# A normed attention layer whose outputs, not its probabilities, are multiplied by the inverse sums

### What is the reference?

```python
xn = x * rsqrt(mean(x * x, axis=-1, keepdims=True) + 1e-5) * norm_w
q = (xn @ wq).reshape(B, T, 16, 8)
k = (cond @ wk).reshape(B, S, 4, 8)
v = (cond @ wv).reshape(B, S, 4, 8)
scores = jnp.einsum('btgrd,bsgd->bgrts', q.reshape(B, T, 4, 4, 8), k) / sqrt(8)
attn = softmax(scores, axis=-1)
out = jnp.einsum('bgrts,bsgd->btgrd', attn, v).reshape(B, T, 128)
return x + out @ wo
```

### What was edited?

In the normed layer:

- the queries and keys are split into a rounded high part and the rest (VectorE makes the rests of the queries, GpSimd the key blocks of the rests), and a tile's scores are three products of rounded parts on each half of the rows;
- GpSimd no longer multiplies the probabilities. It adds the first and second half of each head's 77 exponentials into a buffer `pairs` of 39 columns a head, and VectorE sums that;
- TensorE transposes the exponentials as they are. ScalarE widens the inverse sums of a batch to 8 channels a head, TensorE transposes them, ScalarE copies them to SBUF, and VectorE multiplies the layer's outputs with them, where ScalarE copied the outputs before;
- the sums of squares come from TensorE's transposes of `x` and ScalarE's square with a running sum, in place of a square and products with a column of ones;
- maximum and shift read the scores as two halves of eight heads.

Some buffers have other places, and the four order tables are new throughout, in all layers.

```diff
+IN_PAIRS = (NORMED,)
+NORMED_HALF = HK // 2
+NORMED_AT = (0, 3 * 512 - NORMED_HALF)
...
             def group_scores(l, t):
...
-                for step, (half, at, n) in enumerate(((0, 512, 104), (1, 1024, 208), (0, 0, 512), (1, 616, 408))):
-                    rows = slice(HDIM * half, HDIM * half + HDIM)
-                    keys = group_keys[place(b) // 2][rows, place(b) % 2, at - 2 * GK * half:at - 2 * GK * half + n]
-                    if step == 3:
-                        pe.wait_ge(s_first, t + 1)
-                    mm = nc.tensor.matmul(ps[:, at // 512, at % 512:at % 512 + n], queries[rows, b, j * P:(j + 1) * P],
-                                          keys, start=True, stop=True)
-                    if step == 0:
-                        mm.then_inc(s_first, 1)
+                passes = ((xT_hi, keys), (xT_hi, low_keys), (xT_lo, keys))
+                rest_of_half = 2 * GK - 512
+                def product(half, step, bank, to, at, n):
+                    rows = slice(HDIM * half, HDIM * half + HDIM)
+                    x_, keys_ = passes[step]
+                    return nc.tensor.matmul(ps[:, bank, to:to + n], x_[rows, b, cols], keys_[rows, at:at + n],
+                                            start=(step == 0), stop=(step == 2))
+                product(0, 0, 1, 0, 512, rest_of_half)
+                product(1, 0, 2, 0, rest_of_half, 512)
+                product(0, 1, 1, 0, 512, rest_of_half)
+                product(0, 2, 1, 0, 512, rest_of_half).then_inc(s_first, 1)
+                product(0, 0, 0, 0, 0, 512)
+                product(1, 1, 2, 0, rest_of_half, 512)
+                product(0, 1, 0, 0, 0, 512)
+                product(1, 2, 2, 0, rest_of_half, 512)
+                product(0, 2, 0, 0, 0, 512).then_inc(s_half_scores, 1)
+                pe.wait_ge(s_first, t + 1)
+                for step in range(3):
+                    mm = product(1, step, 1, 512 - rest_of_half, 0, rest_of_half)
                 mm.then_inc(s_scores, 1)
...
             def turn(l, n):
                 if not end:
-                    pe.wait_ge(s_prob, l * TILES + t + 1)
+                    if l == NORMED:
+                        pe.wait_ge(s_exp, l * TILES + t + 1)
+                    else:
+                        pe.wait_ge(s_prob, nth("sum", l, t) - (TILES if l > NORMED else 0))
...
+            def turn_inverses(l, b):
+                bank = take("recs", l, b)
+                pe.wait_ge(s_wide, b + 1)
+                for j in range(TPB):
+                    mm = nc.tensor.transpose(ps[:, bank, j * P:(j + 1) * P], rec_normed[:, j].rearrange("p h d -> p (h d)"),
+                                             ident_sb)
+                mm.then_inc(s_full, 1)
...
             def sums(l, g):
-                    mm = nc.tensor.matmul(ps[:, bank, j:j + 1], xsq[:, j * P:(j + 1) * P], ones[:], start=True, stop=True)
+                    mm = nc.tensor.transpose(ps[:, bank, j * C:(j + 1) * C], xT[:, g, j * P:(j + 1) * P], ident_sb)
...
+            def widen_inverses(l, b):
+                act.wait_ge(s_rec, nth("sum", l, TPB * b + TPB - 1))
+                if b >= 1:
+                    act.wait_ge(s_full, FULL["recs", l, b - 1, 0])
+                wide = rec_of_head[:, b % 2].unsqueeze(3).to_broadcast([P, TPB, HEADS, NORMED_HDIM])
+                nc.scalar.copy(rec_normed[:], wide).then_inc(s_wide, 1)
...
+                nc.scalar.copy(group_out[:, b % 2], ps[:, bank]).then_inc(s_act, 1)
...
-                nc.scalar.copy(sumsq[:, TPB * g:TPB * (g + 1)], ps[:, bank, 0:TPB]).then_inc(s_act, 1)
+                for j in range(TPB):
+                    last = nc.scalar.activation(ps[:, bank, j * C:(j + 1) * C], ps[:, bank, j * C:(j + 1) * C], ACT.Square,
+                                                accum_out=sumsq[:, TPB * g + j:TPB * g + j + 1])
+                last.then_inc(s_act, 1)
...
+            def split_queries(l, b):
+                bank = slot_banks("newx", l, b)
+                dve.wait_ge(s_act, BY_ACT["newx", l, b, 0])
+                nc.vector.tensor_tensor(xT_lo[:, b], ps[:, bank], xT_hi[:, b].bitcast(F32), ALU.subtract).then_inc(s_dve, 1)
...
             def denominators(l, t):
                 dve.wait_ge(s_exp, n + 1)
-                nc.vector.tensor_reduce(tot[:, t % RING], by_head(prob[:, t % RING]), AX.X, ALU.add).then_inc(s_sum, 1)
+                numbers, to = by_head(prob[:, t % RING]), rec[:, t % RING]
+                if l in IN_PAIRS:
+                    dve.wait_ge(s_pairs, nth("sum", l, t) - TILES)
+                    numbers = pairs[:]
...
+                nc.vector.tensor_reduce(tot[:, t % RING], numbers, AX.X, ALU.add).then_inc(s_sum, 1)
...
+            def group_outputs(l, b):
+                dve.wait_ge(s_act, BY_ACT["recs", l, b, 0])
+                dve.wait_ge(s_group, b + 1)
+                nc.vector.tensor_tensor(group_out[:, b % 2], ps[:, OUT_BANK], group_out[:, b % 2], ALU.mult).then_inc(s_kept, 1)
...
+            def low_blocks(l, b):
+                if b == 0:
+                    pool.wait_ge(s_dve, BY_DVE["k", l, 0, 0])
+                pool.wait_ge(s_resid, nth("residual", l - 1, b))
...
+            def add_pairs(l, t):
+                n = l * TILES + t
+                pool.wait_ge(s_exp, n + 1)
+                if n >= 1:
+                    pool.wait_ge(s_sum, n)
+                of_head, half = by_head(prob[:, t % RING]), KEYS // 2
+                nc.gpsimd.tensor_tensor(pairs[:, :, 0:half], of_head[:, :, 0:half], of_head[:, :, half:2 * half], ALU.add)
+                nc.gpsimd.tensor_copy(pairs[:, :, half:], of_head[:, :, 2 * half:]).then_inc(s_pairs, 1)
...
             def normalise(l, t):
-                if l == NORMED:
-                    nc.gpsimd.tensor_tensor(by_head(prob[:, t % RING]), by_head(prob[:, t % RING]),
-                                            rec[:, t % RING].unsqueeze(2).to_broadcast([P, HEADS, KEYS]),
-                                            ALU.mult).then_inc(s_prob, 1)
-                    return
```

More of the change, by code:

```diff
@@ new lines @@
+turn0.16 out0.8 out0.9 out0.10 scores0.12 out0.11 turn0.17 turn0.18 turn0.19 scores0.13 sums1.0 out0.12 newx0.0
+out0.13 out0.14 scores0.14 turn0.20 turn0.21 out0.15 turn0.22 turn0.23 scores0.15 turn0.24 turn0.25 out0.16 out0.17
+turn0.26 turn0.27 scores1.0 out0.18 out0.19 out0.20 scores1.1 turn0.28 vw1.0 out0.21 out0.22 turn0.29 scores1.2 vw1.1
+turn0.30 newx0.1 sums1.1 scores1.3 turn0.31 out0.23 vw1.2 turn1.0 scores1.4 turn1.1 out0.24 out0.25 out0.26 turn1.2
+scores1.5 turn1.3 turn1.4 turn1.5 out0.27 turn1.6 scores1.6 newx0.2 out0.28 out0.29 sums1.2 scores1.7 turn1.7 out0.30
@@ new lines @@
+out0.31 recs1.0 turn1.8 scores1.8 turn1.9 turn1.10 o1.0 o1.1 o1.2 scores1.9 turn1.11 turn1.12 newx0.3 proj1.0
+scores1.10 turn1.13 turn1.14 turn1.15 vw1.3 turn1.16 turn1.17 scores1.11 sums1.3 k2.0 o1.3 scores1.12 o1.4 o1.5
+recs1.1 turn1.18 turn1.19 scores1.13 turn1.20 turn1.21 proj1.1 turn1.22 scores1.14 turn1.23 turn1.24 m2.0 k2.1
+scores1.15 k2.2 k2.3 o1.6 m2.1 m2.2 o1.7 m2.3 m2.4 m2.5 m2.6 o1.8 m2.7 v2.0 scores2.0 turn1.25 turn1.26 v2.1 recs1.2
+scores2.1 turn1.27 turn1.28 turn1.29 turn1.30 turn1.31 scores2.2 v2.2 v2.3 scores2.3 recs1.3 o1.9 proj1.2 turn2.0
@@ new lines @@
+scores2.4 turn2.1 turn2.2 others2.0 o1.10 o1.11 scores2.5 turn2.3 turn2.4 vw2.0 vw2.1 proj1.3 scores2.6 turn2.5
+turn2.6 vw2.2 vw2.3 scores2.7 turn2.7 turn2.8 turn2.9 out2.0 out2.1 out2.2 scores2.8 out2.3 turned2.0 turn2.10
+scores2.9 turn2.11 turn2.12 turn2.13 out2.4 out2.5 scores2.10 out2.6 out2.7 turn2.14 turn2.15 scores2.11 out2.8 out2.9
+out2.10 turn2.16 turn2.17 scores2.12 out2.11 out2.12 out2.13 scores2.13 turn2.18 turn2.19 out2.14 out2.15 turn2.20
+scores2.14 turn2.21 turn2.22 k3.0 k3.1 scores2.15 turn2.23 turn2.24 k3.2 k3.3 m3.0 out2.16 out2.17 m3.1 m3.2 out2.18
@@ new lines @@
+out2.19 m3.3 m3.4 out2.20 out2.21 m3.5 m3.6 out2.22 m3.7 v3.0 scores3.0 turn2.25 v3.1 v3.2 scores3.1 turn2.26 turn2.27
+out2.23 turn2.28 scores3.2 turn2.29 turn2.30 v3.3 rows3.0 scores3.3 turn2.31 turn3.0 out2.24 out2.25 out2.26 scores3.4
+out2.27 turn3.1 out2.28 turn3.2 scores3.5 others3.0 turn3.3 out2.29 out2.30 scores3.6 turn3.4 turn3.5 out2.31
+turned3.0 turn3.6 scores3.7 turn3.7 vw3.0 vw3.1 out3.0 scores3.8 turn3.8 turn3.9 out3.1 out3.2 out3.3 scores3.9 out3.4
+turn3.10 turn3.11 out3.5 out3.6 out3.7 scores3.10 turn3.12 turn3.13 out3.8 turn3.14 turn3.15 scores3.11 out3.9 out3.10
@@ new lines @@
+turn0.12 turn0.13 exp0.9 split2.wk1 v1.0 turn0.14 turn0.15 exp0.10 turn0.16 exp0.11 split2.wk2 split2.wk3 turn0.17
+turn0.18 turn0.19 sums1.0 exp0.12 newx0.0 exp0.13 turn0.20 turn0.21 turn0.22 turn0.23 exp0.14 turn0.24 turn0.25
+turn0.26 turn0.27 exp0.15 turn0.28 vw1.0 exp1.0 turn0.29 vw1.1 turn0.30 newx0.1 turn0.31 sums1.1 vw1.2 turn1.0 exp1.1
+exp1.2 exp1.3 turn1.1 turn1.2 turn1.3 turn1.4 turn1.5 turn1.6 split2.wq0 newx0.2 exp1.4 exp1.5 turn1.7 sums1.2 wide1.0
```

(121 more changed lines are left out.)

131 lines of the change are left out of this document (44 added, 87 removed).

### Where does the old version spend its time?

One profiled execution on the slowest core, in us unless ns is written; L12 is line 12 of the kernel. 1 busy time (PEld: TensorE's weight loads), 2 busy tenths in 40 slices (PEclk: granted clock), 3 DMA queues, 4 the chain that ended last, 5 costly groups with the idle time before them and its releaser, 6 DMA issues.

```text
span 408.3 us, 7101 instructions
## 1 busy us (share of the span) xinstructions
PE 398.1 (97%) x2830; PEld 303.4 (74%) x2830; DVE 349.8 (86%) x451; ACT 249.3 (61%) x402; POOL 218.0 (53%) x177
## 2 busy tenths in 40 slices
PE   8999999999999999999999999999999999999997
PEld 5777866767565556674987867876589859999997
DVE  6769999999898999987999999998778878889760
ACT  4856765655365768676786847655647646743342
POOL 0545697444645459706767547460839516434640
DMA  7421110000000000022220010101110000000000
GB/s 266 153 67 40 54 51 2 0 2 1 0 2 0 2 0 2 26 53 53 77 53 2 21 33 2 51 2 52 34 45 0 3 0 3 14 13 14 26 14 27
DMA packets 8680, 12.85 MB, mean 31 GB/s; under 512 B 942, under 2 KB 3451, under 8 KB 8648
## 3 DMA queue, kind: packets, MB, share of 16 engines
q1 hardware_dynamic: 8472, 12.02, 9.9%
q10 hardware_dynamic: 176, 0.39, 0.3%
HBM read 11.35 MB, written 1.05 MB: 30 GB/s over the span
## 4 chain that ended last, share of the span: by engine, by line
PE 88%; DVE 8%; ACT 3%; issue 1%; DVEq 0%
PE ps L619 20%; PE ps L670 16%; PE ps L630 16%; PE ps L690 9%; PE ps L496 8%; PE ps L598 4%; PE ps L574 3%; PE ps L522 3%; DVE mx L935 2%; DVE prob L945 2%; PE ps L648 2%; PE ps L540 1%; DVE tot L952 1%; PE ps L432 1%; ACT pT L789 1%; PE ps L655 1%
## 5 line engine op out<-in xcount | busy, mean ns | idle before, releaser
L945 DVE TENSOR_TENSOR prob<-ps,mx 128x539 f32<-128x539 f32 (+1 forms) x128 | 96.3, 794 | 6.7 <-PE ps L630 0.4
L789 ACT COPY pT<-ps 128x512 f32<-128x512 f32 x128 | 68.8, 590 | 44.5 <-PE ps L630 43.3
L935 DVE TENSOR_REDUCE mx<-ps 128x16 f32<-128x1232 f32 x64 | 92.2, 1440 | 3.5 <-PE ps L598 1.8
L1062 POOL TENSOR_TENSOR prob<-prob,rec 128x1024 f32<-128x1024 f32 x48 | 91.7, 1910 | 0.0
L952 DVE TENSOR_REDUCE tot<-prob 128x16 f32<-128x1232 f32 x64 | 91.1, 1424 | 0.1
L1060 POOL TENSOR_TENSOR rest<-prob,rec 128x208 f32<-128x208 f32 x48 | 26.4, 551 | 109.6 <-DVE rec L954 104.4
L670 PE MATMUL ps<-pT,vw 128*128 128x512 f32 (+1 forms) x160 | 75.5, 597 | 0.0
L630 PEld LDWEIGHTS ps<-vectors_sb,prob 128*128 128x128 f32 (+1 forms) x544 | 60.7, 140 | 18.0 <-issue 14.0
L630 PE MATMUL ps<-vectors_sb,prob 128*128 128x128 f32 (+1 forms) x544 | 71.5, 274 | 1.2 <-ACT pT L789 0.6
L805 ACT ACTIVATE prob<-prob 128x1232 f32<-128x1232 f32 x48 | 59.5, 1242 | 16.7 <-DVE prob L945 16.7
L619 PE MATMUL ps<-m_hi,xT_hi 128*128 128x512 f32 x144 | 57.1, 396 | 1.0 <-DVE prob L945 1.0
(11 more groups left out here) (113 smaller groups left out, 569.8 us busy)
## 6 DMA issues: line engine op xcount, KB each, us to landing
w_sb<-in_w SPq DMA_DIRECT2D x36, 256.0 KB, 2.7
xT<-in_x SPq DMA_DIRECT2D x4, 256.0 KB, 5.8
out_x<-out_sb SPq DMA_DIRECT2D x7, 128.0 KB, 1.8
ctx_sb<-in_ctx ACTq DMA_DIRECT2D x1, 308.0 KB
w_sb<-in_w SPq DMA_DIRECT2D x2, 128.0 KB, 2.1
vectors_sb<-in_vectors SPq DMA_DIRECT2D x1, 205.5 KB, 4.7
out_x<-out_sb SPq DMA_DIRECT2D x2, 64.0 KB, 1.5
pT<-in_ranks ACTq DMA_DIRECT2D x1, 70.1 KB
```

Of the source, the lines that this page charges most:

```text
L789: last = nc.scalar.copy(to[:, 4 * i:4 * i + 4], ps[:, bank + i].rearrange("p (c n) -> p c n", n=P))
L935: nc.vector.tensor_reduce(mx[:, t % RING], by_heads, AX.X, ALU.max).then_inc(s_max, 1)
L945: nc.vector.tensor_tensor(by_head(prob[:, t % RING])[:, heads], by_heads[:, heads], mx[:, t % RING, heads].unsqueeze(2).to_broadcast([P, n ...
L1062: nc.gpsimd.tensor_tensor(middle, middle, by_two.to_broadcast([P, PAIRS, 2, HALF]), ALU.mult).then_inc(s_prob, 1)
```

### How long did it take before?

| what | before |
|---|---|
| time, median of 3 runs (lowest, highest) | 410.51 us (410.26, 410.56) |
| profiled execution: its time, its span | 410.2 us, 408.3 us |
| busy: TensorE, VectorE, ScalarE, GpSimd | 97%, 86%, 61%, 53% |
| chain of waits by engine | TensorE 88%, VectorE 8%, ScalarE 3% |
| scores of the normed layer, first and last start | 105.6 us, 181.5 us |
| stretch of the chain on VectorE within it | 137.31 to 160.04 us |

### What was predicted before the run?

TensorE and VectorE were taken to set the pace by turns in the normed layer. From 410.5 us, 2.5 from VectorE's stretch, 1 of TensorE's work and about 1 from shorter waits and freer GpSimd gave 406.0 us, range 401.0 to 411.0.

### What happened to the run time?

Run time stayed within half a per cent, up by 0.43%.

The changed kernel took 412.01 us (median of 21 runs, 410.48 to 415.25), the kernel before 410.53 us (21 runs, 410.1 to 411.14): a ratio of 1.0043, 95% interval 1.0030 to 1.0057. It is slower by 0.4%, and its runs spread over 4.8 us where those of before spread over 1.0 us.

What follows compares the result with a forecast made beforehand.

Steps and rivals of the forecast that it cites:

- the stretch where VectorE sets the pace: Normed layer, 137.31 to 160.04 us, chain of waits on VectorE: only there can its lighter load pay, counted as 2.5 us.
- TensorE's own work: Normed layer: scores save 3 us, sums of squares cost the same, new transposes add 2 us; net about 1 us less.
- shorter waits and the freer GpSimd: Normed layer: transposes wait for the exponential only, GpSimd loses its 2251 ns normalisation; about 1 us more saved.
- TensorE and VectorE take turns at setting the pace: Normed layer: TensorE carries most of the chain of waits, VectorE the chain from 137.31 to 160.04 us.
- VectorE ends some 5 us lighter: Normed layer: sums of 0.70 us for 1.35 save about 10.4 us over 16 tiles; added splits and products cost 5.2.
- a tile's scores take 1.2 us in place of 1.4: TensorE, normed layer: twelve products in two row halves take 1.0 to 1.4 us, 1.2 taken; saves 3 us over 16 tiles.
- the sums of squares cost the same: TensorE: sums read as 0.98 us for two batches; as four transposes a batch costs the same 0.49 us.
- the new transposes cost 2 us: TensorE, normed layer: transposes of the inverses add four times 0.49 us, 2 us.
- The strongest way to a slower end: Normed layer: row halves hardly overlap, scores 1.6 us, sum waits in GpSimd's queue; 413.5 us. Chance of slower: 0.18.

### Why was the prediction wrong?

The change was forecast to save 4.5 us of 410.5: 2.5 out of the stretch where VectorE sets the pace, 1 of TensorE's own work and 1 from shorter waits. It cost 1.5. The main cause is twofold. At full clock nothing was gained: TensorE saved 5.7 us on the normed layer's scores, sums of squares and setup products, and spent 6.2 us more on other steps, 1.8 on the new transposes of the inverses, 2.0 us more on the transposes of exponentials, 2.4 us more on queries, projections and context products (waits included). And in 11 of 21 runs TensorE's mean clock was 0.992 to 0.996; in the traced one of them it fell to half clock for 6.8 us of layer 0, and layer 0 took 85.5 us. With eight unused products in the wait ahead of that stretch the clock stayed full in all 12 runs, layer 0 took 82.5 us, and the kernel 411.1 us where it had taken 412.0: 0.9 us of the 1.5.

The step that failed is the 3.5 us that were to come out of waits, 2.5 by a lighter VectorE and 1 by "shorter waits and the freer GpSimd". From the first scores to the end TensorE was idle for 8.2 us before, and for 8.4 us in the changed kernel at full clock, though the eight unused products there fill 1.15 us of a wait. Its own work fell by about 1.2 us, much as forecast (an estimate: 377.3 us busy in both, less those 1.15; the ends of products are modelled).

Point by point:

- That TensorE and VectorE take turns at setting the pace: only in part. Both can, in the changed kernel: with one of three score products left out, TensorE had 4.8 us less to do in layer 1 and the kernel got 4.8 us faster; with VectorE's sums back at 77 columns a head, 16 times 1.43 us in place of 0.79, it got 4.1 us slower. But in the kernel before, while the chain of waits stayed on VectorE, TensorE was busy for 22.0 of the 22.7 us too (from and to, length, busy time of TensorE, its weight loads, VectorE and the others):

```profile
137.31:160.04 22.73, 21.99 (x136) 13.02 (x136) 22.07 (x26) 15.97 (x30) 16.02 (x10) 1.00 0.00 1
```

- That VectorE ends some 5 us lighter: 3.9 us by the busy times (349.8 to 345.9). The sum took 0.79 us where 0.70 was scaled from the number of columns, and a split of queries or a product 0.69 where 0.57 stood for it.
- That this is worth 2.5 us: too much, and the first part of the failed step. By the row above TensorE stood idle for 0.7 us of that stretch, and for 1.8 us in the whole normed layer, so a lighter VectorE had little to give back there, as far as modelled busy times can tell; the layer's idle time then was 2.3 us. The 4.1 us that the long sums cost are a price in the changed kernel, where VectorE has splits and products besides, and not a gain over the kernel before.
- That a tile's scores take 1.2 us in place of 1.4: right, 1.17 us on the chain, 3.1 us saved in all. The Trainium skill, "TensorE: Matmul & The Clock Gate", Part 3, The mechanism, says that products on different row groups overlap in the array; the trace agrees, since a tile's twelve products on two halves of the rows took 1.17 us, and the big layers' nine products of the same 3,696 columns on all rows 1.72.
- That the sums of squares cost the same: wrong, by a misread row. Eight product records belong to one batch, not to two, so the step was 0.98 us a batch and is 0.5 now: 1.7 us saved.
- That the new transposes cost 2 us: right, 1.8 us in the trace, and 1.3 us in the time when they were left out with the widening.
- That waits get shorter by about 1 us: wrong, the second part of the failed step. TensorE's transposes do wait for less, the exponential only, but the normed layer's transposes and the waits behind them went from 18.9 to 20.8 us. Twice in layer 1 TensorE now stands idle behind transposes, 0.51 us each, until ScalarE's copy of 1.08 us frees a slot of PSUM. It is not the work on the inverses: without the widening and the copies of inverses both waits stood where they were. That the new order causes them is argued from the chain, not shown, and why the other steps took longer stays open.
- What the forecast left out altogether is that the tables were new in layer 0 as well. There ScalarE makes two splits of `x` ahead of a copy that TensorE waits for, TensorE's wait grew from 0.81 to 1.27 us, and the half clock follows 1.2 us after its end. That filling the wait removes it was shown. That the order alone brings it was not; with the new steps put into the old tables the one trace has full clock there, but about half of the changed kernel's runs have full clock too. The Trainium skill, same page, HAM oscillation, describes a kernel whose TensorE is throttled again in each wait of about 3 to 5 us for a DMA. Here 0.50 of the clock was granted behind a wait of 1.27 us, so this trace shows the throttling after a much shorter wait than the page's example.
- The strongest way to a slower end was put at scores of 1.6 us and sums waiting in GpSimd's queue. The scores did not do it. The queue can cost much: with the new steps set into the old tables VectorE waited 11.2 us for the pair sums, a part of the 34 us by which that kernel was slower. In the change's own tables that wait is 0.8 us.

Of the 0.6 us that remain at full clock, 0.25 lie behind the first scores by the traces. By subtraction about 0.3 lie ahead of them; the first scores start at 23.1 to 24.1 us in seven traces of changed kernels and at 22.8 in the one of before. With one trace of before this is not settled. With the old order put back from the eighth tile of layer 2 on, the kernel took 0.2 us less.

### What carries over to other kernels?

Where one engine is busy 97% of the time, write the change as a ledger of that engine's steps, waits included, over the whole kernel. Work taken from another engine pays only where the busy one stands idle for it: look up its idle time in the stretch, since a chain of waits can run over the other engine for 22.7 us while the busy one idles for 0.7. Here 5.7 us of TensorE's savings went into its other steps. A stage-by-stage difference misleads when the order of steps moves over the borders: layer 1 looked 1.6 us faster and layer 2 1.9 us slower, and the kernel was slower by 0.6 us. When the order of an early stage changes, look at the granted clock of several runs, since about half of the runs here showed nothing, and fill a wait of TensorE ahead of small products before giving up on the new order.

### What did the runs show of the hardware that was not expected?

The same program had a mean clock of 0.992 to 0.996 in 11 of 21 runs and of 0.999 or 1.000 in the others. In the traced one the wait ahead of the half clock was of 1.27 us, half a microsecond longer than before, and layer 0 took 2.9 us more than with the wait filled. Eight products of 0.145 us each, whose results nothing reads, kept the clock at 0.999 or 1.000 in 12 runs of 12.

Half the columns of a sum are not half its time: 624 columns took 793 ns, 1,232 took 1,424 to 1,425 ns.
